# GNN forward pass, prelude: small row steps ahead of the x tiles, small loads ahead of the x loads, folding's block products spread over seven steps

## The diff under test

Four things. ScalarE issues the load of x step 0, waits until the row loads and the table loads have landed, and then issues x steps 1 to 5. ScalarE takes the square root (`scalar_root`) ahead of all copies instead of ahead of the copy of step 5. TensorE takes `tensor_lines`, `tensor_back` and `tensor_counts` ahead of all x tiles instead of after steps 1, 2 and 3. The 13 block products of folding, which stood together after step 10, stand in twos after steps 16 to 22, and the later folding steps move from 13, 14, 15, 17 and 19 to 24, 25, 26, 28 and 30. VectorE's program is the same.

```diff
--- before.py
+++ after.py
@@ -533,15 +533,18 @@
         split(W.const[:], crow3[:], [W.ident[0:3, k:k + 1] for k in range(3)])
         dve.sem_inc(folded, 1)
 
-    def tensor(pe):
-        pe.wait_ge(loaded, 16 * len(loads))
-        pe.wait_ge(made, 8)
-        pe.wait_ge(linT_centred, 1)
-        for b in range(13):
+    def tensor_blocks(pe, blocks):
+        if 0 in blocks:
+            pe.wait_ge(loaded, 16 * len(loads))
+            pe.wait_ge(made, 8)
+            pe.wait_ge(linT_centred, 1)
+        for b in blocks:
             if b >= 2:
                 pe.wait_ge(block_copied, b - 1)
             pe.matmul(bank[b % 2][:, 0:P], raw_post[:, b * P:(b + 1) * P], raw["linT"][:],
                       start=True, stop=True).then_inc(block_made, 1)
+
+    def tensor_bias(pe):
         pe.matmul(bank[3][0:1, P:2 * P], cols[:, B_POST:B_POST + 1], raw["linT"][:], start=True, stop=True)
 
     def tensor_own(pe, k):
@@ -573,7 +576,7 @@
     def done(eng):
         eng.wait_ge(folded, 1)
 
-    return dict(sync=sync, gpsimd=gpsimd, vector=vector, tensor=tensor, tensor_own=tensor_own, tensor_last=tensor_last,
+    return dict(sync=sync, gpsimd=gpsimd, vector=vector, tensor_blocks=tensor_blocks, tensor_bias=tensor_bias, tensor_own=tensor_own, tensor_last=tensor_last,
                 tensor_rows=tensor_rows, ready=ready, done=done)
 
 
@@ -638,6 +641,9 @@
         sp.dma_start(prev[:], A["prev_row"]).then_inc(loaded, 16)
         sp.dma_start(wt[:], A["w_row"]).then_inc(loaded, 16)
 
+    def arrived(eng):
+        eng.wait_ge(loaded, 48)
+
     def sync_store(sp):
         sp.wait_ge(full, 1)
         sp.dma_start(D["keep"], keep[:]).then_inc(stored, 16)
@@ -706,7 +712,7 @@
         dve.wait_ge(turned_counts, 1)
         return [tokens[:, k * TPG * EG:(k + 1) * TPG * EG].rearrange("p (t g) -> p g t", t=TPG) for k in range(2)]
 
-    return dict(sync=sync, sync_store=sync_store, vector_begin=vector_begin, vector=vector, vector_last=vector_last,
+    return dict(sync=sync, arrived=arrived, sync_store=sync_store, vector_begin=vector_begin, vector=vector, vector_last=vector_last,
                 tensor_lines=tensor_lines, tensor_back=tensor_back, tensor_counts=tensor_counts, counts=counts)
 
 
@@ -733,6 +739,9 @@
         for out, src in ((dsti[:], "dst_tok"), (nxt[:], "next_tok"), (prev[:], "prev_tok"), (Ed.coef[:, 0:ET], "w_tok"), (Ed.src0[:, 0:ET], "src_tok"),
                          (Ed.dst0[:], "dst0_tok")):
             sp.dma_start(out, A[src]).then_inc(loaded, 16)
+
+    def arrived(eng):
+        eng.wait_ge(loaded, 16 * LOADS)
 
     def sync_base(sp):
         sp.wait_ge(tables, 3)
@@ -806,7 +815,7 @@
         eng.wait_ge(tabled, 1)
         eng.wait_ge(stored, 16)
 
-    return dict(sync=sync, sync_base=sync_base, vector_begin=vector_begin, vector=vector, vector_first=vector_first,
+    return dict(sync=sync, arrived=arrived, sync_base=sync_base, vector_begin=vector_begin, vector=vector, vector_first=vector_first,
                 vector_scalers=vector_scalers, scalar_root=scalar_root, scalar=scalar, gpsimd=gpsimd, done=done)
 
 
@@ -887,8 +896,12 @@
         if j + BUFS < Q:
             load(act, j + BUFS)
 
-    def begin(act):
-        for j in range(min(BUFS, Q)):
+    def begin(act, small_loads):
+
+        load(act, 0)
+        for loads in small_loads:
+            loads(act)
+        for j in range(1, min(BUFS, Q)):
             load(act, j)
 
     pieces = []
@@ -1197,10 +1210,9 @@
 
         @block.scalar
         def _(act):
-            marks["begin"](act)
+            marks["begin"](act, (rows["arrived"], tables["arrived"]))
+            tables["scalar_root"](act)
             for j in range(Q):
-                if j == 5:
-                    tables["scalar_root"](act)
                 marks["copy"](act, j)
             marks["move"](act)
             tables["scalar"](act)
@@ -1209,9 +1221,15 @@
         @block.tensor
         def _(pe):
             fold["ready"](pe)
-            between = {1: (rows["tensor_lines"],), 2: (rows["tensor_back"],), 3: (rows["tensor_counts"],), 10: (fold["tensor"],),
-                       13: (lambda pe: fold["tensor_own"](pe, 0),), 14: (lambda pe: fold["tensor_own"](pe, 1),),
-                       15: (lambda pe: fold["tensor_own"](pe, 2),), 17: (fold["tensor_last"],), 19: (fold["tensor_rows"],)}
+            rows["tensor_lines"](pe)
+            rows["tensor_back"](pe)
+            rows["tensor_counts"](pe)
+            between = {28: (fold["tensor_last"],), 30: (fold["tensor_rows"],)}
+            for b in range(13):
+                between.setdefault(16 + b // 2, []).append(lambda pe, b=b: fold["tensor_blocks"](pe, (b,)))
+            between[22].append(fold["tensor_bias"])
+            for k in range(3):
+                between[24 + k] = (lambda pe, k=k: fold["tensor_own"](pe, k),)
             for j in range(Q + 1):
                 if j < Q:
                     marks["turn"](pe, j)
```

## The program it belongs to

```python
# layer 1: a GCN whose weight comes from the best nodes
score = X @ p / jnp.linalg.norm(p)
top_vals, top_idx = jax.lax.top_k(score, c)            # c = 128
X_tilde = X[top_idx] * jnp.tanh(top_vals)[:, None]
W = _gru_step(X_tilde, W0, w_ih, w_hh, b_ih, b_hh)
deg = jnp.zeros((n,), XW.dtype).at[dst_sl].add(w_sl)   # edges and self loops
dinv = jnp.where(deg > 0, jax.lax.rsqrt(deg), 0.0)
norm = dinv[src_sl] * w_sl * dinv[dst_sl]
out = jnp.zeros_like(XW).at[dst_sl].add(norm[:, None] * XW[src_sl])
...
# the four layers
x = _layernorm(x + _L0_gnn_ref(...))    # GCN
x = _layernorm(x + _L1_gnn_ref(...))    # PNA: max, min, mean, std of messages, W_post then W_lin
x = _layernorm(x + _L2_gnn_ref(...))    # attention over the edges and a feed-forward part
x = _layernorm(x + _L3_gnn_ref(...))    # max of messages, then a small network
```

## Baseline

| what | us |
|---|---|
| time, median of 3 runs (lowest, highest) | 3557.58 (3553.16, 3558.81) |
| the profiled execution, its span | 3559.84, 3558.1 |
| TensorE busy, whole span | 3017.6 (85%) |
| GpSimd busy, whole span | 2504.1 (70%) |
| last product of the scores on TensorE ends | 120.40 |
| top search on VectorE begins (`k_v<-score`, first) | 123.05 |
| TensorE idle ahead of the 52.59 block product of `fold_weights` | 8.48 |
| first x tile of the dense pass on TensorE | 295.18 |

### Its profile

One profiled execution on the slowest core, in us unless ns is written; L12 is line 12 of the kernel. 1 busy time (PEld: TensorE's weight loads), 2 busy tenths in 40 slices (PEclk: granted clock), 3 DMA queues, 4 the chain that ended last, 5 costly groups with the idle time before them and its releaser, 6 DMA issues. The chain is left out here.

```text
span 3558.1 us, 54394 instructions
## 1 busy us (share of the span) xinstructions
PE 3017.6 (85%) x11490; PEld 2016.8 (57%) x11490; DVE 2720.7 (76%) x6900; ACT 2289.4 (64%) x5259; POOL 2504.1 (70%) x2721
## 2 busy tenths in 40 slices
PE   7314999999999977999699999969999998677776
PEld 4202555555555546777499999945555554344343
DVE  4673999999999966778599999959999998333322
ACT  3202999999999976777333434439999998333333
POOL 5776999999999966777344444436666774677776
PEclk9656999999999997999799999989999999888887
DMA  8102455554544533444234334322332231333321
GB/s 284 59 2 63 164 174 174 174 174 170 173 172 172 173 118 100 118 124 123 82 103 114 113 109 115 106 74 77 86 87 83 80 86 53 85 86 84 85 78 53
DMA packets 262118, 404.65 MB, mean 114 GB/s; under 512 B 61938, under 2 KB 104135, under 8 KB 262033
## 3 DMA queue, kind: packets, MB, share of 16 engines
q1 hardware_dynamic: 204920, 304.18, 26.6%
q0 software_dynamic: 44032, 73.90, 8.5%
q10 hardware_dynamic: 13081, 25.69, 2.1%
HBM read 213.15 MB, written 194.37 MB: 115 GB/s over the span
## 5 line engine op out<-in xcount | busy, mean ns | idle before, releaser
L217 POOL TENSOR_TENSOR dn_rstd<-dn_var,w_minus_half 128x4 f32<-128x4 f32 x294 | 303.1, 1034 | 20.0 <-DVE dn_var L202 16.8
L1524 POOL DMA_INDIRECT p_src<-table_x,e_src x196 | 214.4, 1094 | 91.8 <-issue 53.4
L609 POOL DMA_INDIRECT scratch_node_row<-o_own,e_out x196 | 194.3, 991 | 90.7 <-issue 62.4
L1324 PEld LDWEIGHTS d_pair<-w_gru_both,d_xT 128*128 128x128 f32 x784 | 194.2, 328 | 97.7 <-ACT d_xT L1362 95.1
L1324 PE MATMUL d_pair<-w_gru_both,d_xT 128*128 128x256 f32 x784 | 227.7, 435 | 18.4 <-ACT d_xT L1362 15.9
L2358 POOL DMA_INDIRECT out_rows<-m_x,e_out_first x196 | 197.2, 1006 | 62.5 <-issue 58.5
L1524 POOL DMA_INDIRECT m_src<-table_x,e_src_first x196 | 190.8, 973 | 70.3 <-issue 47.0
L1557 POOL DMA_INDIRECT g_src<-scratch_wide,e_src x196 | 191.9, 979 | 64.0 <-issue 45.4
L1524 POOL DMA_INDIRECT a_src<-table_x,e_src x196 | 200.8, 1024 | 47.6 <-issue 37.1
L1837 POOL TENSOR_TENSOR pn_rstd<-pn_var,w_minus_half 128x4 f32<-128x4 f32 x49 | 51.0, 1042 | 257.0 <-DVE pn_var L202 257.0
L1566 POOL DMA_INDIRECT g_own<-in_x,e_dst x196 | 201.8, 1029 | 38.4 <-issue 38.4
(11 more groups left out here) (486 smaller groups left out, 9759.0 us busy)
## 6 DMA issues: line engine op xcount, KB each, us to landing
table_x<-d_x SPq DMA_DIRECT2D x294, 256.0 KB, 2.7
d_x<-in_x_wide SPq DMA_DIRECT2D x97, 262.0 KB
scratch_wide<-d_x SPq DMA_DIRECT2D x97, 262.0 KB, 2.2
out_rows<-d_x SPq DMA_DIRECT2D x97, 256.0 KB
s_x<-in_x ACTq DMA_DIRECT2D x31, 768.0 KB, 9.4
table_x<-g_x SPq DMA_DIRECT2D x49, 256.0 KB, 2.2
scratch_post<-g_post SPq DMA_DIRECT2D x49, 256.0 KB, 2.4
p_rc<-scratch_rcount SPq DMA_DIRECT2D x49, 256.0 KB, 3.5
```

The source lines that it names most:

```text
L217: pool.tensor_tensor(self.rstd[s][:], self.var[s][:], minus_half[:], ALU.pow).then_inc(self.rooted[s], 1)
L609: pool.indirect_dma_start(out=D["node_row"], out_offset=bass.IndirectOffsetOnAxis(ap=Ed.out[:, t:t + 1], axis=0), in_=self.own[:, t, :], i ...
L1324: mm = pe.matmul(pair[s][:, 2 * t * P:2 * (t + 1) * P], xT[s][:, t:GROUP:TPG], W.gru_both[:], start=True, stop=True, skip_group_check=True)
L1524: pool.indirect_dma_start(out=self.rows[s][:, t * P:(t + 1) * P], out_offset=None, in_=self.table, in_offset=bass.IndirectOffsetOnAxis(ap= ...
```

## A guess before measuring

GpSimd's scatters were taken to bound the prelude; row loads 3.5 us earlier and 7 us of saved waits bring o_own 10.5 us earlier, less perhaps 0.5 for slower scatters, giving 3547.5 us, range 3541 to 3555.

## Measured

Change in run time: -0.21%.

The changed kernel took 3546.21 us (median of 15 runs, 3538.38 to 3550.46) beside 3553.16 us for the kernel before (15 runs, 3546.03 to 3558.81). The ratio is 0.9979, 95% interval 0.9970 to 0.9988: faster by 7.5 us, with 4.3 to 10.7 us inside the interval. The two medians alone differ by 6.95 us.

What follows compares the result with a forecast made beforehand.

Steps and rivals of the forecast that it cites:

- a gain of over 0.2%: Whole kernel: faster by over 0.2% was given a chance of 0.74, within 0.2% 0.2, slower 0.06.
- What bounds the prelude: Part the change touches: GpSimd's 176 scatters, from 33.59 us to the lookup at 265.02, set its end, not TensorE.
- the chain through the scores: Index for the lookup: about 8 us of slack; scores end near 112 us, top search 118, index 252.
- The waits for TensorE: VectorE's chain to o_own: idles 4.05, 1.50 and 3.26 us; about 1.9 of 8.8 us kept, 7 saved.
- ScalarE's root: After the issue of x loads 1 to 5, estimated to end about 16 us: costs nothing or 1 us.
- The row loads: Start of VectorE's chain: with only the first x load beside them they land about 3.5 us earlier.
- 0.5 us more: GpSimd's scatters: perhaps 0.5 us slower, as x loads now run beside them longer.
- The strongest way to the slower side: Held-back x loads starve TensorE: index 16 us later, near 273, lookup 8 us late, time 3566 us; slower had chance 0.06.

## Afterwards

### Why the prediction was right, and where it missed

The main cause of the measured gain is that GpSimd's 176 scatters start 8.47 us earlier (25.12 instead of 33.59 us). They start when VectorE has made their input, `o_own`, and run one after the other in both kernels with nothing but their own issue between them (0.30 us); the lookup of the top nodes stands behind them in GpSimd's program, and what follows moves with it: lookup 8.07 us earlier, dense pass 8.21 us earlier, time 7.5 us shorter (ratio 0.9979, 0.9970 to 0.9988; 6.95 us by the medians). With the scatters held until 34.82 us (1.23 us later than before the change) and all else of the change in place, the dense pass began at 291.64 us, against 291.56 before the change, and the ratio was 1.0009.

**The time came close partly by luck.** The prediction of 3547.5 us takes 10 us off 3557.58 us, the median of three runs; 15 runs of the same kernel gave 3553.16 us. That start was 4.4 us too high and the forecast gain about 3 us too large, and the two nearly cancel against the 3546.21 us measured. The prediction also gave a chance of 0.74 to a gain of over 0.2%; the gain was 0.21%, and its interval of 0.12 to 0.30% does not tell whether it is over 0.2%.

**What bounds the prelude was right.** The prediction said that GpSimd, not TensorE, sets the end, and that the chain through the scores (x tiles, top search, index for the lookup) has slack. Folding's new places alone brought the index 9.96 us earlier, and the ratio was 0.9992 with 1 inside its interval; the lookup moved by 0.98 us, with scatters that had started 0.57 us earlier.

**The waits for TensorE were sized right.** On the way to `o_own` VectorE waited three times for small steps of TensorE that stood behind x tiles, 8.81 us in all. The prediction kept 1.9 of it and saved 7; 1.99 us were left and 6.82 saved. With only these steps and ScalarE's root moved, the scatters started at 25.63 us.

**The row loads were the missed term.** The row loads are what VectorE's first row step waits for. The prediction had them land 3.5 us earlier with only the first x load beside them; they landed 0.20 us earlier (first row step at 9.10 instead of 9.30 us). The first x load, one megabyte on the other queue, is what holds them: with it put behind them too, the first row step came at 5.08 us. Holding back steps 1 to 5 of x did next to nothing for this step: among the five kernels that issue the first x load at once it came between 8.31 and 9.60 us, and two of them with the same loads in the same order had 8.31 and 9.10 us. It did shorten the six table loads, from 7.8 to 11.4 us down to 4.8 to 5.8 us, but VectorE waited for none of them. With the first x load behind them as well they took 2.3 to 2.6 us. The Trainium skill, "DMA: Bandwidth & Descriptors", section "Queues, rings and completion order", says that each DMA engine takes turns between the queues that have work for it, a packet at a time. No trace here shows the turns; small loads on SyncE's queue that take longer beside large ones on ScalarE's are what such turns would bring about, and the times above agree with it.

**A second term was missed the other way and made up 1.46 us.** The prediction let ScalarE's root, taken ahead of the x copies, cost nothing or 1 us. In fact VectorE had waited 1.46 us for the root before and waits no more, because the root no longer stands behind x copies and the load of its table (1.28 us) is done ahead of its input. ScalarE ended issuing x loads at 16.64 us, where 16 had been estimated, and ran the root at 19.07 us, 0.40 us after VectorE's degree step began; before the change it was 3.52 us after. Sum: 6.82 + 0.20 + 1.46 = 8.48 us, where 10.5 were forecast for `o_own`.

**The scatters took 0.40 us longer.** From the first scatter to the lookup it is 231.83 us instead of 231.43, where 0.5 us more had been allowed. Whether the x loads beside them cost this is not shown: with folding's new places alone, where the scatters start as late as before the change, it is 231.02 us, a difference of the same size.

**The chain through the scores came out nearly as forecast, and it matters.** The scores ended at 109.22 us (112 forecast), the top search began at 116.35 (118 forecast), right behind folding on VectorE and the preparation of the search, and the index came at 250.18 (252 forecast). This left 6.6 us before the lookup. With the small steps and the root moved alone, folding's block products still stalled TensorE for 4.81 us, the index came at 259.08 us, and the lookup stood 2.83 us waiting for it, so the dense pass began at 285.75 us instead of 283.35. So by these traces 5.81 of the 8.21 us come from the small steps and the root alone, and 2.40 need folding's spread or the new load order beside them; the ratios (0.9980 and 0.9979) are too coarse to confirm the 2.40. Which of the two it takes was not run apart. Folding's spread with the old load order had the index at 247.00 us, but with x tiles that began at 7.00 us, so it suggests that the spread is enough and does not show it.

**The strongest way to the slower side did not come.** The prediction had feared that held-back loads starve TensorE and make the index 16 us late. x tiles did start later, at 18.57 instead of 7.37 us, but from then on TensorE never waited for a load: it turned the tile of step 16 at 59.40 us, when the kernel before, after its stall, was at step 11 (59.73 us).

### What to carry to other kernels

Find the engine whose program order holds back the step that everything follows, here 176 scatters on GpSimd one after the other, and go back to what starts them; closing an idle gap on a busier engine (8.48 us on TensorE here) brought no gain clear of noise while that queue stayed where it was (ratio 0.9992, 0.9982 to 1.0003). Once the queue is moved forward, the chain that had slack can become the new end (with the small steps and the root alone it cut off 2.4 us, by the traces), so it has to be moved along. The three small loads at the head of the chain were delayed here by one large load on another queue, and holding back the second to sixth large load did nothing for them as long as the first stayed. Measure the kernel before as often as the changed one: three runs put it 4.4 us too high, over half of the gain.

### What the runs showed of the hardware

One load of 1,024 KB issued on ScalarE's queue beside nine loads of 100 KB on SyncE's, which are issued in the first 5.5 us, doubled the time that the six later ones took to land (about 5.3 instead of 2.5 us). The step that waits for the first three came 3.2 to 4.5 us later in the five kernels with that load beside them than in the one without it. With seven more x loads, 4,096 KB in all, issued right behind the 1,024 KB, the six later ones took 7.8 to 11.4 us.

Issuing loads took time of the engine that did it: ScalarE spent 4.38 us on four x loads in the changed kernel, 6.58 us in the kernel before and 7.13 us where all of x stood behind the small loads; a single one took 0.37 to 0.41 us later in the changed kernel, between x copies. In the kernel with all of x behind the small loads the root's input was made at 15.01 us, and the root came at 19.20 us, behind the last issue (17.87 us) and the load of its table (1.28 us).
